# Between the two layers: moments of the second norm taken from the first's, its apply on ScalarE, projections straight from x_all, nine groups written out

## The edit

The second norm's moments follow from the first one's: after the first norm a row has mean 0 and variance v / (v + eps), so both factors come out of one reciprocal and one square root over `[P, 2, 4]`, and `xn` is computed straight from `hp` as hp * scale + shift, by ScalarE. The second statistics and the second apply on VectorE are gone. TensorE reads its stationary operand from x_all, without the copies into `ots`. `hp`, `xn`, the small tiles, `ta` and `tb` have two buffers, by the parity of the group. The nine groups are unrolled on all engines.

```diff
-        ots = [m.sb(f"ots{k}", [P, 2, P]) for k in range(4)]
-        hp = m.sb("hp", [P, 4, C])
-        xn = [m.sb(f"xn{k}", [P, C]) for k in range(4)]
-        n1, n2 = NormGroup(m, "n1"), NormGroup(m, "n2")
+        hp = [m.sb(f"hp{k}", [P, 4, C]) for k in range(2)]
+        xn = [m.sb(f"xn{k}", [P, 4, C]) for k in range(2)]
+        stats = [m.sb(f"stats{k}", [P, 4, 6]) for k in range(2)]
+        mv = [m.sb(f"mv{k}", [P, 4, 2]) for k in range(2)]
+        inv = [m.sb(f"inv{k}", [P, 2, 4]) for k in range(2)]
+        rstd = [m.sb(f"rstd{k}", [P, 2, 4]) for k in range(2)]
+        shift = [m.sb(f"shift{k}", [P, 4]) for k in range(2)]
         acc = [m.psum(f"acc{k}", [P, 512]) for k in range(4)]
-        ta = m.psum("ta", [P, 512])
-        tb = m.psum("tb", [P, 512])
+        ta = [m.psum(f"ta{k}", [P, 512]) for k in range(2)]
+        tb = [m.psum(f"tb{k}", [P, 512]) for k in range(2)]
...
-                load_heads(sp, ots, ots_in, acc_done, x_all, 0)
...
-                def group(g, last=False):
-                    if not last:
-                        load_heads(sp, ots, ots_in, acc_done, x_all, g + 1)
+                for g in range(GROUPS):
                     sp.wait_ge(hp_done, 4 * g + 4)
-                    sp.dma_start(kept_d[bass.ds(512 * g, 512), :].rearrange("(t p) c -> p t c", p=P), hp[:, :, :]).then_inc(kept, 16)
-
-                with sp.Fori(0, GROUPS - 1) as g:
-                    group(g)
-                group(GROUPS - 1, True)
-                sp.wait_ge(kept, 16 * GROUPS)
+                    sp.dma_start(kept_d[512 * g:512 * g + 512, :].rearrange("(t p) c -> p t c", p=P),
+                                 hp[g % 2][:, :, :]).then_inc(kept[g % 2], 16)
+                sp.wait_ge(kept[0], 16 * (GROUPS // 2 + 1))
+                sp.wait_ge(kept[1], 16 * (GROUPS // 2))
...
                 def add(g):
-                    after(dve, kept, 16 * g)
-                    after(dve, y_done, 4 * g)
+                    if g > 1:
+                        dve.wait_ge(kept[g % 2], 16 * (g // 2))
+                        dve.wait_ge(xn_done, 4 * (g - 1))
+                        dve.wait_ge(y_done, 4 * (g - 1))
                     for k in range(4):
                         dve.wait_ge(acc_done, 4 * g + k + 1)
-                        dve.tensor_tensor(hs[k], acc[k][:, 0:C], rows_of(g)[k], ALU.add).then_inc(hp_done, 1)
-                    norm_stats(dve, n1, hs, g + 1, hp_done)
-                    norm_inverse(dve, n1, g + 1)
-
-                def second(g):
-                    after(dve, t_done, g)
-                    norm_apply(dve, n2, [x[:, :] for x in xn], rows_of(g), g + 1, xn_done)
-
-                def first(g):
-                    norm_apply(dve, n1, rows_of(g), hs, g + 1, y_done)
-                    after(dve, xn_done, 4 * g)
-                    norm_stats(dve, n2, rows_of(g), g + 1, y_done)
-                    norm_inverse(dve, n2, g + 1)
-
-                def group(g):
-
+                        dve.tensor_tensor(hp[g % 2][:, k, :], acc[k][:, 0:C], h[:, 4 * g + k, :], ALU.add).then_inc(hp_done, 1)
+
+                def moments(g):
+
+                    b = g % 2
+                    for k in range(4):
+                        dve.wait_ge(hp_done, 4 * g + k + 1)
+                        dve.bn_stats(stats[b][:, k, :], hp[b][:, k, :]).then_inc(stat_done, 1)
+                    if g > 1:
+                        dve.wait_ge(shift_done, g - 1)
+                        dve.wait_ge(y_done, 4 * (g - 1))
+                    for k in range(4):
+                        dve.wait_ge(stat_done, 4 * g + k + 1)
+                        dve.bn_aggr(mv[b][:, k, :], stats[b][:, k, :]).then_inc(mv_done, 1)
+                    dve.wait_ge(mv_done, 4 * g + 4)
+                    if g > 1:
+                        dve.wait_ge(rstd_done, g - 1)
+                    dve.tensor_scalar(inv[b][:, 0, :], mv[b][:, :, 1], EPS, None, ALU.add).then_inc(eps_done, 1)
+                    dve.tensor_scalar(inv[b][:, 1, :], mv[b][:, :, 1], 1.0 + EPS, EPS * EPS, ALU.mult, ALU.add).then_inc(eps_done, 1)
+                    dve.wait_ge(eps_done, 2 * g + 2)
+                    dve.reciprocal(inv[b][:, :, :], inv[b][:, :, :]).then_inc(inv_done, 1)
+
+                def apply(g):
+
+                    b = g % 2
+                    dve.wait_ge(rstd_done, g + 1)
+                    if g > 1:
+                        dve.wait_ge(xn_done, 4 * (g - 1))
+                    dve.scalar_tensor_tensor(out=shift[b][:, :], in0=mv[b][:, :, 0], scalar=-1.0, in1=rstd[b][:, 1, :],
+                                             op0=ALU.mult, op1=ALU.mult).then_inc(shift_done, 1)
+                    for k in range(4):
+                        dve.tensor_scalar(h[:, 4 * g + k, :], hp[b][:, k, :], mv[b][:, k, 0:1], rstd[b][:, 0, k:k + 1],
+                                          ALU.subtract, ALU.mult).then_inc(y_done, 1)
+
+                add(0)
+                moments(0)
+                for g in range(1, GROUPS):
                     add(g)
-                    second(g - 1)
-                    first(g)
-
-                add(0)
-                first(0)
-                group(1)
-                with dve.Fori(2, GROUPS) as g:
-                    group(g)
-                second(GROUPS - 1)
+                    apply(g - 1)
+                    moments(g)
+                apply(GROUPS - 1)
 
             @block.scalar
             def _(act):
                 act.wait_ge(const_in, 16 * 5)
 
-                def group(g):
-                    norm_root(act, n2, g + 1)
-                    if not (isinstance(g, int) and g == GROUPS - 1):
-                        norm_root(act, n1, g + 2)
+                def root(g):
+                    b = g % 2
+                    act.wait_ge(inv_done, g + 1)
+                    if g > 1:
+                        act.wait_ge(y_done, 4 * (g - 1))
+                        act.wait_ge(xn_done, 4 * (g - 1))
+                    act.activation(rstd[b][:, :, :], inv[b][:, :, :], ACT.Sqrt).then_inc(rstd_done, 1)
+
+                def normalize(g):
+                    b = g % 2
+                    act.wait_ge(shift_done, g + 1)
+                    act.wait_ge(rstd_done, g + 1)
+                    if g > 1:
+                        act.wait_ge(t_done, g - 1)
+                    for k in range(4):
+                        act.activation(xn[b][:, k, :], hp[b][:, k, :], ACT.Identity, scale=rstd[b][:, 1, k:k + 1],
+                                       bias=shift[b][:, k:k + 1]).then_inc(xn_done, 1)
+
+                def affine(g):
                     act.wait_ge(t_done, g + 1)
-                    act.activation(x_all[:, 0, bass.ds(512 * g, 512)], ta[:, :], ACT.Identity, scale=gain[:, 0:1], bias=gain[:, 1:2]).then_inc(t_out, 1)
-                    act.activation(x_all[0:CB, 1, bass.ds(512 * g, 512)], tb[0:CB, :], ACT.Identity, scale=gain[0:CB, 2:3], bias=gain[0:CB, 3:4]).then_inc(t_out, 1)
-
-                norm_root(act, n1, 1)
-                group(0)
-                with act.Fori(1, GROUPS - 1) as g:
-                    group(g)
-                group(GROUPS - 1)
+                    act.activation(x_all[:, 0, 512 * g:512 * g + 512], ta[g % 2][:, :], ACT.Identity, scale=gain[:, 0:1], bias=gain[:, 1:2]).then_inc(t_out, 1)
+                    act.activation(x_all[0:CB, 1, 512 * g:512 * g + 512], tb[g % 2][0:CB, :], ACT.Identity, scale=gain[0:CB, 2:3], bias=gain[0:CB, 3:4]).then_inc(t_out, 1)
+
+                root(0)
+                normalize(0)
+                for g in range(1, GROUPS):
+                    root(g)
+                    affine(g - 1)
+                    normalize(g)
+                affine(GROUPS - 1)
...
+                def project(g):
+                    for k in range(4):
+                        if g > 0:
+                            pe.wait_ge(hp_done, 4 * g - 3 + k)
+                        for s in range(2):
+                            mm = pe.matmul(acc[k][:, 0:C], x_all[:, s, 512 * g + P * k:512 * g + P * k + P], wp[:, s, :],
+                                           start=(s == 0), stop=(s == 1))
+                        mm.then_inc(acc_done, 1)
+
                 def transposes(g):
-                    after(pe, t_out, 2 * g)
+                    b = g % 2
+                    if g > 1:
+                        pe.wait_ge(t_out, 2 * (g - 1))
                     for k in range(4):
                         pe.wait_ge(xn_done, 4 * g + k + 1)
-                        pe.transpose(ta[:, P * k:P * k + P], xn[k][:, 0:P], ident[:, :])
-                        mm = pe.transpose(tb[0:CB, P * k:P * k + P], xn[k][:, P:C], ident[:, :])
+                        pe.transpose(ta[b][:, P * k:P * k + P], xn[b][:, k, 0:P], ident[:, :])
+                        mm = pe.transpose(tb[b][0:CB, P * k:P * k + P], xn[b][:, k, P:C], ident[:, :])
                     mm.then_inc(t_done, 1)
 
-                def group(g):
-
```

(55 more changed lines are left out.)

## What the kernel has to compute

```python
def _layernorm(x, g, b):
    mu = jnp.mean(x, axis=-1, keepdims=True)
    var = jnp.var(x, axis=-1, keepdims=True)
    return (x - mu) * jax.lax.rsqrt(var + EPS) * g + b       # EPS = 1e-5
...
h = h + _L0_attn_ref(_layernorm(h, axis=-1), ...)            # ends in a projection 192 -> 192
h = h + _L0_ffn_ref(_layernorm(h, axis=-1), ...)             # begins with _layernorm(., ln1_g, ln1_b), then qkv
```

## Baseline

| what | value |
| --- | --- |
| median of 3 runs | 1370.4 us (1352.03, 1370.4, 1370.75) |
| profiled execution | 1359.3 us, span 1357.3 us |
| TensorE matmul, weight load | busy 79%, 70% of the span |
| VectorE, ScalarE, GpSimd | busy 60%, 47%, 33% |
| granted TensorE clock, mean over the span | 0.876 of full |
| `between`: first weight load issued to the last ScalarE write | 402.0 to about 490.4 us |
| copies of the heads (`mid_ots`) | 36 of 128 KB, median 2.2 us to landing |
| stores of `hp` | 9 of 384 KB, median 2.6 us to landing |

### Profiler output for the unedited kernel

How to read it: one execution, slowest core, us unless ns; L and a number is a source line. 1 busy time by engine, 2 the same in 40 slices (tenths; PEclk the granted TensorE clock), 3 DMA queues, 4 the chain that set the end, 5 groups by cost and what they waited for, 6 DMA issues and landing times. The chain is left out here.

```text
span 1357.3 us, 30951 instructions
## 1 busy us (share of the span) xinstructions
PE 1071.7 (79%) x10432; PEld 956.3 (70%) x10432; DVE 814.6 (60%) x2631; ACT 635.8 (47%) x1311; POOL 445.3 (33%) x581
## 2 busy tenths in 40 slices
PE   5737899999976529999999868840499999999960
PEld 5726777777755527887888657740499999999960
DVE  5466487888757873777777746752244444444426
ACT  0132477777641123777776511210355665555620
POOL 5624576666600022222222016661022222222220
PEclk8857999999988858999999965655699999999995
DMA  9933767666624335666555244423678888888829
GB/s 272 151 82 93 170 159 162 154 142 149 141 44 124 93 77 134 148 141 146 132 139 139 46 106 135 137 77 78 188 218 244 247 240 246 239 234 240 242 76 300
DMA packets 153935, 213.32 MB, mean 157 GB/s; under 512 B 40186, under 2 KB 117114, under 8 KB 153660
## 3 DMA queue, kind: packets, MB, share of 16 engines
q1 hardware_dynamic: 141148, 191.35, 54.9%
q0 software_dynamic: 9024, 18.53, 5.2%
q10 hardware_dynamic: 3616, 1.55, 0.6%
HBM read 144.22 MB, written 55.34 MB: 147 GB/s over the span
## 5 line engine op out<-in xcount | busy, mean ns | idle before, releaser
L708 DVE TENSOR_REDUCE qkv_w_mt_ps<-qkv_w_s_ps 69x6 f32<-69x414 f32 x256 | 150.7, 589 | 122.8 <-PE qkv_w_s_ps L820 122.8
L1649 PE MATMUL moe_down<-moe_w,moe_ht 128*128 128x192 f32 x1008 | 170.6, 326 | 0.0
L1536 POOL DMA_INDIRECT y_scratch<-moe_y,moe_place x84 | 80.7, 961 | 269.8 <-DVE moe_y L1603 257.9
L608 ACT ACTIVATE qkv_w_qs<-qkv_w_mt_ps,qkv_w_parity 24x414 fp32r<-24x414 f32 x256 | 139.9, 593 | 53.7 <-PE qkv_w_mt_ps L844 47.8
L1649 PEld LDWEIGHTS moe_down<-moe_w,moe_ht 128*128 128x128 f32 x1008 | 162.8, 190 | 0.0
L820 PE MATMUL qkv_w_s_ps<-qkv_w_ks,qkv_w_qs 96*69 96x140 f32 x1536 | 157.3, 238 | 5.3 <-DMA qkv_w_ks<-parts_scratch 3.5
L1568 ACT ACTIVATE moe_ht<-moe_up,moe_b 128x256 f32<-128x256 f32 x252 | 105.4, 471 | 110.4 <-PE moe_up L1640 108.1
L820 PEld LDWEIGHTS qkv_w_s_ps<-qkv_w_ks,qkv_w_qs 96*69 96x69 f32 x1536 | 120.5, 140 | 32.6 <-DMA qkv_w_ks<-parts_scratch 4.0
L1583 DVE TENSOR_TENSOR moe_lo<-moe_raw,moe_hi 128x768 fp32r<-128x768 f32 x42 | 40.3, 959 | 159.9 <-ACT moe_hi L1550 159.9
L625 ACT ACTIVATE qkv_w_pt<-qkv_w_st_ps 69x414 f32<-69x414 f32 x256 | 127.8, 512 | 10.8 <-PE qkv_w_st_ps L853 7.7
L853 PE MATMUL qkv_w_st_ps<-qkv_w_qs,qkv_w_ks 128*69 128x140 f32 x768 | 100.8, 240 | 24.1 <-ACT qkv_w_qs L608 24.1
(11 more groups left out here) (233 smaller groups left out, 2631.0 us busy)
## 6 DMA issues: line engine op xcount, KB each, us to landing
moe_w<-w2T_dram SPq DMA_DIRECT2D x42, 576.0 KB, 4.1
qkv_w_qs<-parts_scratch SPq DMA_DIRECT2D x192, 105.0 KB, 4.4
qkv_w_ks<-parts_scratch SPq DMA_DIRECT2D x96, 210.0 KB, 5.1
moe_raw<-w1T_dram SPq DMA_DIRECT2D x42, 384.0 KB
moe_raw<-w1T_dram SPq DMA_DIRECT2D x84, 192.0 KB
parts_scratch<-qkv_w_high SPq DMA_DIRECT2D x32, 420.0 KB, 2.5
parts_scratch<-qkv_w_low SPq DMA_DIRECT2D x32, 420.0 KB, 3.0
moe_xr<-queue_scratch SPq DMA_DIRECT2D x42, 193.0 KB, 2.6
```

Of the source, the lines that this page charges most:

```text
L608: act.activation(qs[c % 3][PARTS:PARTS + 2 * HEADS, x, :, PITCH * b:PITCH * b + SEQ], mt_ps[PARTS:PARTS + 2 * HEADS, 0:SEQ].unsqueeze(1).t ...
L708: dve.tensor_reduce(nm[b2][:, 6 * half:6 * half + 6], s_ps[half][0:SEQ, 0:6 * PITCH].rearrange("p (h t) -> p h t", t=PITCH)[:, :, 0:SEQ], ...
L1536: pool.indirect_dma_start(y_d, bass.IndirectOffsetOnAxis(place[t % 3][:, j:j + 1], 0), y[k][:, j, :], None).then_inc(stored[k], 16)
L1649: mm = pe.matmul(down[j % 2][:, 0:C], ht[k][:, s, P * j:P * j + P], w2[t % 3][:, s, :], start=(s == 0), stop=(s == 5))
```

## Measured

Run time went down by 3.4%.

| | before | changed |
| --- | --- | --- |
| median, first series | 1370.6 us (4 runs) | 1318.2 us (1312.3 to 1323.0, 4 runs) |
| ratio to before, 95% interval | | 0.966 [0.959, 0.972] |
| profiled execution, span | 1359.3, 1357.3 us | 1318.4, 1316.7 us |
| the stage between the attentions | 89.4 us | 50.3 us |
| from one group's first add to the next, steady | 8.63 us | 4.19 us |

The stage is measured from the start of the DMA of `mid_wp` to the first memset of the second attention, also in all that follows: 402.0 to 491.4 us before, 409.6 to 459.9 us after.

The account below looks back on a forecast made before the run. VectorE's order of work was taken to bound the stage between the attentions; eight periods shorter by 3.05 us (24 us) plus about 4 at the ends, 28 us off a middle near 1365, gave 1338 us, between 1322 and 1352.

Parts of the forecast that it names:

- VectorE bounds the stage, not the head copies or the store: Between the attentions, VectorE's own order of work fills each group's 8.65 us; TensorE and ScalarE have room.
- VectorE's new period: Per group between the attentions: 8.65 us less 3.86 removed plus 0.4 for two small added operations, 5.2 us.
- TensorE as the next limit: Between the attentions, TensorE would need 7 to 8 us a group fully at half clock; average period 5.6 us.
- ScalarE near 3.2 us a group: Four normalising passes add 1.3 us; with root and two affine passes ScalarE stays near 3.2 us, with room.
- The ends: First and last group of the stage, where the second statistics lie bare in the chain: about 4 us saved.
- 28 us off: Whole kernel: eight periods of 3.05 us saved, 24 us, plus about 4 from the first and last group.
- The way to the other side: Clock stays at half through the stage and handoffs lengthen each period beyond 8.65 to about 9.3 us: 1376 us.
- a lengthening ring: ScalarE-TensorE-ScalarE handoffs, now one ring with VectorE, lengthen each group's period to about 9.3 us at half clock.

## Afterwards

### Why the prediction held in direction and fell short in size

The main cause of the measured outcome: VectorE's own sequence sets the period of a group in the stage between the attentions, and the change shortened it from 8.63 to 4.19 us. Over the eight intervals between nine groups (71.1 against 35.5 us from first to last add) that is 35.6 us; with 0.7 us at the start and 2.7 us behind the last add it makes the 39 us that the stage lost (89.4 to 50.3). The whole kernel gained 52 us in one series and 36 in another, by their medians. Against the one trace of the kernel before, the two traces of the changed kernel are 40.6 and 30.5 us shorter in span, while the stage alone lost 39.1 and 39.6 us. The difference is in other stages, which moved by up to 7 us from trace to trace, and runs that were not traced: the median before was 1370.6, 1365.8 and 1362.4 us in three series. The largest such move was the first attention's, 5 to 7 us longer in both traces of the changed kernel at a granted clock of 0.94 instead of 0.96, though it comes ahead of the change and has the same instructions; why was not settled.

How the 4.44 us of a period divide was measured step by step:
- 1.16 us: the groups written out, with waits on constants, and the semaphore steps behind four waits a group gone. With that alone in the kernel before, the period was 7.47 us and the whole 1358.7 against 1365.8 us.
- 0.60 us: waits tile by tile, two buffers and products straight from x_all. Buffers and waits were not run apart, and with the copies put back in the changed kernel the steady period stayed at 4.19 us; 0.56 us of the 0.60 lies between steps whose waits became tile by tile. With the second norm put back on VectorE in the changed kernel, the period was 6.87 us.
- 1.51 us: no second statistics, aggregate and reciprocal of its own. With only the four passes of the second norm's apply put back on VectorE, the period was 5.36 us.
- 1.17 us: that apply moved to ScalarE.

So the second norm is 2.68 of 4.44 us, six tenths, and the waits and steps between instructions four tenths.

Point by point:
- VectorE bounds the stage, not the head copies or the store: right. The changed kernel has it busy 4.93 of 5 us, and with the 36 head copies put back the stage was only 2.4 us longer.
- VectorE's new period, forecast at 5.2 us and measured at 4.19: this is the step that failed. It took the removed rows off the old period and left the other steps where they stood. But 1.76 of the 8.63 us went while both norms were still on VectorE (6.87 us with the second norm put back in the changed kernel): register and semaphore steps of the loop, and steps that waited for all four tiles of the step just before. From statistics to aggregate the spacing went from 1.29 to 1.05 us, from add to the step behind it from 1.29 to 1.07, from the last reciprocal to the next add from 0.71 to 0.17. The forecast had counted only the part of it that lay inside what it removed.
- TensorE as the next limit, which raised the average period to 5.6 us: it didn't come, and this addition moved the forecast further from the 4.19 us measured. The granted clock was 1.00 in every stretch from 420 to 450 us, with TensorE busy up to 4.55 of 5 us. The clock of 0.57 that the forecast took from a stretch before had not set the period either: with only the groups written out, VectorE kept its 7.47 us through a stretch at 0.57 and one at 1.00. Stretches at 0.83 or less stood in the steady part of the kernels with periods of 8.63, 7.47 and 6.87 us, and none at 5.36 and 4.19; that the longer wait between groups is what lowers the clock is a likely reading, not a tested one.
- ScalarE near 3.2 us a group: the four normalising passes took 1.85 us, not 1.3, and root, affine and normalising together about 3.4 of 4.19. It had room all the same: with those passes put on VectorE instead, the period was 1.17 us longer, and they take 1.16 us there, so the relief of ScalarE gave nothing.
- The ends, forecast at 4 us: about right, 0.7 us ahead of the first add and 2.7 us behind the last.
- 28 us off and 1338 us: the stage lost 39 us, and the 11 us between are the period's error, 1.39 us (4.44 against 3.05) in each of eight intervals. The whole came out at 1318.2 us in the first series, 4 us under the range of 1322 to 1352, and at 1326.2 in the second, inside it; which side of 1322 it fell on was up to stages that the change does not touch. Faster by over 2% was given 0.63, and both medians are.
- The way to the other side, the clock at half through the stage and a lengthening ring: it didn't occur in the changed kernel. There the half clock ended at about 416 us, in the first group, and no stretch between 420 and 450 us had less than the full clock. But the ring exists: with each group's apply moved behind its own moments, TensorE had half its clock for 3 us from 420 us on, its transposes kept ScalarE waiting for 2.70 us, the root came late, VectorE stood idle for 1.77 us, and that interval took 5.99 instead of 4.49 us. The 1376 us given for it are not its own sum: eight periods longer by 0.65 us are 5 us, from 1365 about 1370.

### What to carry to other kernels

When an engine sets a period, compare the period with its busy time first, here 7.61 busy of 9 us: the time between the instructions may go as well, and with it some of the spacing between steps, when a loop is written out and each tile waits only for its own predecessor (here 1.76 of 8.63 us). A low clock in a stage where TensorE waits for another engine need not stay once the wait is shorter: here 0.57 to 1.00 at a period of 8.63 us became 1.00 at 4.19. And of two successive norms the second one's moments come out of the first one's, which here saved 2.68 us a group on the engine that counts.

### What the runs showed of the hardware

- ScalarE's pass over 128x192 from SBUF with a scale and a bias per partition took 540 ns in the median, one every 0.44 us; a plain copy of 192 columns out of PSUM took 321 ns before. The Trainium skill, "ScalarE: Activation LUTs", section "What ACT_TABLE_LOAD costs", gives 280 ns and 0.833 ns a column with one per-partition operand, and about 93 ns for another; by that page the estimate for 192 columns is 533 ns, and the trace agrees (540).
- On VectorE a step of four small instructions (the aggregates of 128x6) came 0.12 us sooner when each waited for its own tile, written one step earlier, than when all waited for the last one (1.17 to 1.05 us from statistics to aggregate). The Trainium skill, "VectorE: DVE Perf Modes", section "The DRAIN you can't avoid", reports that a semaphore after each of eight copies cost nothing over one after the last; that is the signal, and no run here changed the signals alone; here it is the wait for a result that has only just come, which these rows show at about a tenth of a microsecond.
- With the head copies put back, four copies of 0.63 us issue each and a store of 0.60 take 3.1 of SyncE's 4.19 us a group, and TensorE waited for copies up to 1.6 us; at a period of 8.63 us no wait for them shows from 426 to 478 us.
- The first attention, with the same instructions in all eight traces, took 303.1 to 304.6 us at a granted clock of 0.95 or 0.96 and 308.4 to 311.4 us at 0.92 to 0.94.
